# Two orders of first loads, a gate done one unit early and a split in two: an edit to a mixture-of-experts residual kernel

## The chip, the core and the metric

The kernel runs on one core of one Trainium2 chip. The metric is the device time of one execution in microseconds (us), lower is better. TensorE is the matrix engine (PE; PEld is its weight load), VectorE is DVE, ScalarE is ACT, GpSimd is POOL, and SyncE (SP) only issues DMAs here. ScalarE issues a few as well.

## The reference

Input x has 4 batches of 512 rows of 256 columns. Four stages each add a residual:

```python
x = x + L0(x, cond_8, ...)   # gated MLP: 2 of 8 experts per batch (top 2 of softmax(cond)), plus a shared one; inner size 1024
x = x + L1(x, cond_8, ...)   # gated MLP of 1 expert (argmax), inner size 512, silu, with biases
x = x + L2(x, cond_8, ...)   # x @ (sum_g y_g * weight_g * mask)^T + bias
x = x + L3(x, cond_8, ...)   # x @ W_base^T + b_base + 2 * LoRA mixed over 8 experts
# inside L0, per expert:
h = gelu(x @ gate) * (x @ up)        # [512, 1024], in 8 chunks of 128 columns here
out += weight * (h @ down)
```

All of it is in float32.

## The kernel before

Every float32 operand of a matmul is split in two parts, high (rounded) and low (the rest), and a product is three matmuls: high by high, high by low, low by high. So TensorE's work is long runs of 128x512 matmuls, three per product. ScalarE makes most high parts (an `ACT.Copy` to the rounded type), VectorE the low parts (a subtraction), and both also turn gate and up into the hidden (Gelu, multiply).

A chunk of an expert (an "own" hidden) is: gate and up on TensorE (`gate_or_up`, 6 matmuls each, into banks bank_a and bank_b), Gelu of bank_a on ScalarE (`activate`, L719), the product with bank_b on VectorE (`hidden`, L1029 or L1031), the high part (`hidden_hi`, L727), the low part (`hidden_lo`, L1037), and then on TensorE the down (`down`, L1695 to L1699), six matmuls of which the last two need the low part. The down of one chunk comes after the gate and up of the next.

The shared expert's chunks are done for two batches at once, in "units": units 0 to 5 for batches 0 and 1 during the end of batch 0, units 6 to 13 for batches 2 and 3 (`b == JOINT`) during the end of batch 2. A unit is seven products (`pair_product_of`, L1928 to L1930) on sums of weights and of x, with copies of banks by ScalarE (L814, L829, L834) and additions by VectorE (L1504, L1519, L1535) between them, and one own hidden woven in. The weights of a unit are split by `pair_main_hi` (gate and up L785, down L787) and `pair_main_lo` (L1484), their sums by `pair_sums` (L1472 to L1477) and `pair_sums_hi` and `_lo` (L791, L1489). `first_unit_end` is the end of unit 0.

The order on each engine is written out by hand and the engines meet only at semaphores. `PIECE_ORDER` is the order in which SyncE loads pieces of weights (two chunks each, four DMAs) into three raw slots. `load_piece` waits until the piece before in its slot has been split (`split_lo`, or `pair_w_lo` for a piece of a unit). Between pieces SyncE also loads the next x (`load_x`, L528) and the three weights of L1 (`first_l1`, L517).

At the start SyncE issues the two column halves of x of batch 0, up's first block, the second chunk's gate and up, and the first two down blocks (L533 to L541). ScalarE issues gate's first block and, later, gate's and up's blocks for x's second half (L996). TensorE transposes x (L1882), ScalarE rounds it (L999), VectorE makes high and low parts of the weights (`first_parts`, L1634 and L1636; `first_down_parts`, L1625 and L1627) and x's low parts (L1642). `first_gate_up` is the first chunk on TensorE (L1715 to L1721).

## Time and profile before

| | us |
|---|---|
| median of 3 runs | 482.12 (481.70, 482.12, 482.14) |
| the profiled execution | 480.59 |
| its span, first to last instruction | 478.9 |
| TensorE busy | 474.0 |
| VectorE busy | 395.2 |
| ScalarE busy | 275.8 |
| GpSimd busy | 36.2 |

The times in the profile are of one execution, counted from the first instruction of its span; the runs' times include what lies around the span. An engine's busy time is the sum of its operations, and a matmul's end is modelled, so the starts of matmuls tell more than their busy time. The chain of work that ended last follows, from the last instruction back, what released each step; in it a matmul has the time to the next step and not its own duration. In the other rows a bracket gives how long the engine sat idle before the operation and what ended that.

### The profile page before, as it was taken

Reading aid. Unit: us, or ns where it says so; the run is one execution under the profiler, and the core shown is the slowest. Engines: PE = TensorE matmul, PEld = TensorE weight load, DVE = VectorE, ACT = ScalarE, POOL = GpSimd, SP = SyncE. Lnnn points to the kernel's source line nnn. Section 1 sums busy time; section 2 is a strip of 40 time slices with the busy share of each in tenths; the row PEclk is TensorE's granted clock in tenths of the full one; section 3 lists DMA queues with packets and bytes.
Section 4 is the critical chain, followed back from the end, with each engine's and each line's share of the span. In section 5 each row is a group of like instructions: output and inputs, shape, how many; then the busy total and the mean of one; then the engine's idle time right before and its main releaser. Section 6 shows DMA issues by size and latency. Waiting matters only on the chain.

```text
span 478.9 us, 6821 instructions
## 1 busy us (share of the span) xinstructions
PE 474.0 (99%) x2164; PEld 394.1 (82%) x2164; DVE 395.2 (83%) x688; ACT 275.8 (58%) x453; POOL 36.2 (8%) x63
## 2 busy tenths in 40 slices
PE   8999999999999999999999999999999999999997
PEld 6888878888888888888888888888888888888886
DVE  6789888888987897889988889898887799965465
ACT  5667586665554663465647466676665365545332
POOL 2753200000100000200000020000001000000000
PEclk9999999999999999999999999999999999999999
DMA  6979981413287263324480062404059324000002
GB/s 181 228 221 264 155 142 61 132 34 100 69 148 160 47 148 93 110 69 130 101 165 0 2 175 69 131 1 131 1 119 206 74 66 131 3 1 1 0 1 88
DMA packets 112971, 47.35 MB, mean 99 GB/s; under 512 B 66504, under 2 KB 111704, under 8 KB 112936
## 3 DMA queue, kind: packets, MB, share of 16 engines
q1 hardware_dynamic: 109584, 41.24, 35.2%
q0 software_dynamic: 2624, 5.23, 4.9%
q10 hardware_dynamic: 728, 0.46, 0.3%
q8 instruction: 17, 0.28, 0.3%
q14 instruction: 18, 0.15, 0.1%
HBM read 44.81 MB, written 2.10 MB: 98 GB/s over the span
## 4 chain that ended last, share of the span: by engine, by line
PE 98%; DMA 1%; SPq 0%; DVE 0%; DVEq 0%; issue 0%
PE bank_a L1671 8%; PE bank_a L1672 8%; PE bank_a L1673 8%; PE bank_b L1673 8%; PE bank_b L1672 8%; PE bank_b L1671 8%; PE out L1699 4%; PE out L1695 4%; PE out L1696 4%; PE tail L1699 4%; PE tail L1695 4%; PE tail L1696 4%; PE bank_a L1928 3%; PE bank_a L1930 3%; PE bank_a L1929 3%; PE out L1673 2%
## 5 line engine op out<-in xcount | busy, mean ns | idle before, releaser
L727 ACT ACTIVATE hid_hi<-hid 128x512 fp32r<-128x512 f32 x84 | 53.1, 632 | 77.8 <-DVE hid L1029 45.5
L1037 DVE TENSOR_TENSOR hid_lo<-hid,hid_hi 128x512 fp32r<-128x512 f32 x84 | 57.7, 687 | 17.3 <-ACT hid_hi L727 17.2
L1029 DVE SCALAR_TENSOR_TENSOR hid<-bank_b,mine,hid 128x512 f32<-128x512 f32 x64 | 47.6, 744 | 20.9 <-PE bank_b L1673 19.8
L719 ACT ACTIVATE hid<-bank_a 128x512 f32<-128x512 f32 x68 | 40.4, 594 | 41.7 <-PE bank_a L1673 39.6
L1018 DVE TENSOR_TENSOR res_lo<-raw,res_hi 128x768 fp32r<-128x768 f32 x36 | 34.2, 950 | 1.7 <-ACT res_hi L706 1.7
L706 ACT ACTIVATE res_hi<-raw 128x768 fp32r<-128x768 f32 x36 | 30.2, 839 | 1.1 <-DMA raw<-in_L_cond_skill_down 0.9
L1671 PE MATMUL bank_a<-x_hi,res_hi 128*128 128x512 f32 x74 | 28.9, 391 | 0.0
L1018 DVE TENSOR_TENSOR w_lo<-raw,w_hi 128x768 fp32r<-128x768 f32 x30 | 28.5, 951 | 0.4 <-ACT w_hi L706 0.4
L1672 PE MATMUL bank_a<-x_lo,res_hi 128*128 128x512 f32 x74 | 28.8, 390 | 0.0
L1673 PE MATMUL bank_a<-x_hi,res_lo 128*128 128x512 f32 x74 | 28.8, 389 | 0.0
L1672 PE MATMUL bank_b<-x_lo,res_hi 128*128 128x512 f32 x73 | 28.4, 389 | 0.0
L1671 PE MATMUL bank_b<-x_hi,res_hi 128*128 128x512 f32 x73 | 28.4, 389 | 0.0
L1673 PE MATMUL bank_b<-x_hi,res_lo 128*128 128x512 f32 x73 | 28.4, 389 | 0.0
L706 ACT ACTIVATE w_hi<-raw 128x768 fp32r<-128x768 f32 x30 | 25.1, 837 | 1.1 <-DMA raw<-in_L_cond_skill_down 1.1
L1671 PE MATMUL bank_a<-x_hi,w_hi 128*128 128x512 f32 x60 | 23.4, 390 | 0.0
L1672 PE MATMUL bank_a<-x_lo,w_hi 128*128 128x512 f32 x60 | 23.4, 390 | 0.0
L1673 PE MATMUL bank_a<-x_hi,w_lo 128*128 128x512 f32 x60 | 23.3, 389 | 0.0
L1671 PE MATMUL bank_b<-x_hi,w_hi 128*128 128x512 f32 x60 | 23.3, 389 | 0.0
L1672 PE MATMUL bank_b<-x_lo,w_hi 128*128 128x512 f32 x60 | 23.3, 389 | 0.0
L1673 PE MATMUL bank_b<-x_hi,w_lo 128*128 128x512 f32 x60 | 23.3, 389 | 0.0
L846 ACT ACTIVATE c<-bank_a 128x512 f32<-128x512 f32 x14 | 8.4, 599 | 23.9 <-PE bank_a L1930 23.9
L1928 PE MATMUL bank_a<-x_hi,w_hi 128*128 128x512 f32 x56 | 22.0, 393 | 0.0
(355 smaller groups left out, 1321.4 us busy)
## 6 DMA issues: line engine op xcount, KB each, us to landing
raw<-in_L_cond_skill_down SPq DMA_DIRECT2D x64, 128.0 KB, 3.2
raw<-in_L_cond_skill_gate SPq DMA_DIRECT2D x31, 256.0 KB, 3.1
raw<-in_L_cond_skill_up SPq DMA_DIRECT2D x31, 256.0 KB, 3.3
raw<-in_L_cond_shared_down SPq DMA_DIRECT2D x18, 128.0 KB, 3.6
raw<-in_L_cond_shared_gate SPq DMA_DIRECT2D x8, 256.0 KB, 3.3
raw<-in_L_cond_shared_up SPq DMA_DIRECT2D x8, 256.0 KB, 3.5
early<-in_L_cond_weight POOLq DMA_DIRECT2D x2, 1024.0 KB, 7.3
raw_gate<-in_L_cond_W_gate SPq DMA_DIRECT2D x16, 128.0 KB, 3.1
```

The source lines that it names most:

```text
L706: nc.scalar.activation(split_slots(b, i)[0], own_raw(b, i), ACT.Copy).then_inc(split_hi, 1)
L719: nc.scalar.activation(hid[:, tile_of(g)], bank_a[tile_of(g)][:, :], func, **kw).then_inc(act_ready, 1)
L727: nc.scalar.activation(hid_hi[:, tile_of(g)], hid[:, tile_of(g)], ACT.Copy).then_inc(hid_hi_ready, 1)
L1018: nc.vector.tensor_tensor(lo, own_raw(b, i), hi.bitcast(F32), ALU.subtract).then_inc(split_lo, 1)
L1029: ins = nc.vector.scalar_tensor_tensor(tile, bank, weight, tile, ALU.mult, ALU.mult)
L1037: nc.vector.tensor_tensor(hid_lo[:, tile], hid[:, tile], hid_hi[:, tile].bitcast(F32), ALU.subtract).then_inc(hid_lo_ready, 1)
L1671: nc.tensor.matmul(out, w_hi_, v_hi, start=start, stop=False)
L1672: nc.tensor.matmul(out, w_hi_, v_lo, start=False, stop=False)
L1673: return nc.tensor.matmul(out, w_lo_, v_hi, start=False, stop=stop)
L1695: nc.tensor.matmul(banks[:, j, :], hi[:, 4 + j], hid_hi[:, tile], start=start, stop=False)
L1696: nc.tensor.matmul(banks[:, j, :], lo[:, 4 + j], hid_hi[:, tile], start=False, stop=False)
L1699: ins = nc.tensor.matmul(banks[:, j, :], hi[:, 4 + j], hid_lo[:, tile], start=False, stop=stop)
```

## The change

- In the first loads, SyncE issues gate's and up's blocks for x's second half right behind that half; ScalarE no longer issues them. The two first down blocks are issued by ScalarE, each behind its rounding of a half of x, and no longer by SyncE.
- VectorE makes the parts of the first down block after the first hidden, and those of the second after the first hidden's low part.
- SyncE loads x of batch 1 after piece own 6 instead of own 4, and W_up of L1 after piece own 14 instead of before it.
- In unit 0 (`first_unit_end`) TensorE does the gate of unit 1's own hidden at the end; unit 1 leaves it out at its old place and does its first down group ahead of product 4.
- In unit 6 (joint unit 0 of batches 2 and 3) ScalarE rounds the down blocks of the next unit behind its copy L834 instead of ahead of L829, and VectorE makes their low part behind L1519 instead of ahead of it.

```diff
--- before.py
+++ after.py
@@ -531,15 +531,12 @@
             for k in range(KD):
                 cols = slice(k * P, (k + 1) * P)
                 sp.dma_start(x_nat[:, 0, :, cols], x_rows[0][:, :, cols]).then_inc(x0_in[k], 16)
-                if k == 0:
-                    sp.dma_start(raw[:, raw_slot(0), 2, 0:P], shared[1][0:P, 0:P]).then_inc(first_in[0], 16)
+                for n, w in ((0, shared[0]), (2, shared[1])):
+                    if (k, n) != (0, 0):
+                        sp.dma_start(raw[:, raw_slot(0), n + k, 0:P], w[k * P:(k + 1) * P, 0:P]).then_inc(first_in[k], 16)
             for n, w in ((0, shared[0]), (2, shared[1])):
                 sp.dma_start(raw[:, raw_slot(0), n:n + 2, P:2 * P],
                              w.rearrange("(k p) i -> p k i", p=P)[:, :, P:2 * P]).then_inc(second_in, 16)
-            for c in range(2):
-                cols = slice(c * P, (c + 1) * P)
-                sp.dma_start(raw[:, raw_slot(0), 4:6, cols], shared[2][cols, :].rearrange("p (j d) -> p j d", j=KD))\
-                  .then_inc(first_down_in[c], 16)
             def first_l1(n):
                 sp.wait_ge(*((l3_turn, 2), (l3_lo, 1))[n % 2])
                 load_l1(sp.value_load(opcode_index(0), min_val=0, max_val=E - 1), *l1_weights[n])
@@ -560,12 +557,13 @@
                 if kind == "own" and own_skill >= 0 and own_skill % MLP_CHUNKS == 0:
                     rows = skill_rows(b, own_skill // MLP_CHUNKS)
                 load_piece(j, *(rows if kind == "own" and own_skill >= 0 else shared))
-                if (kind, b, c) == ("own", 0, 4):
+                if (kind, b, c) == ("own", 0, 6):
                     load_x(1)
                 if (kind, b, c) == ("own", 0, 12):
                     first_l1(0)
                 if (kind, b, c) == ("joint", 0, 4):
                     first_l1(1)
+                if (kind, b, c) == ("own", 0, 14):
                     first_l1(2)
                 if (kind, b, c) == ("own", 1, 6):
                     sp.wait_ge(turn_f, 3 * C1)
@@ -773,6 +771,17 @@
 
             def pair_main_hi(b, m):
 
+                pair_gates_hi(b, m)
+                pair_down_hi(b, m)
+
+            def pair_down_hi(b, m):
+
+                blocks, _, _ = pair_raw(b, m)
+                wait(act, pair_down, 2 * (PAIRED[b] + m - 2))
+                nc.scalar.activation(w_hi_blocks[:, down_blocks(b, m)], blocks[:, 4:6], ACT.Copy).then_inc(pair_w_hi, 1)
+
+            def pair_gates_hi(b, m):
+
                 unit = PAIRED[b] + m
                 blocks, landed, count = pair_raw(b, m)
                 act.wait_ge(landed, count)
@@ -783,8 +792,6 @@
                 else:
                     act.wait_ge(pair_product, PRODUCTS * (unit - 1))
                 nc.scalar.activation(w_hi_blocks[:, main_blocks(m)], blocks[:, 0:4], ACT.Copy).then_inc(pair_w_hi, 1)
-                wait(act, pair_down, 2 * (unit - 2))
-                nc.scalar.activation(w_hi_blocks[:, down_blocks(b, m)], blocks[:, 4:6], ACT.Copy).then_inc(pair_w_hi, 1)
 
             def pair_sums_hi(b, m):
                 act.wait_ge(pair_w_sum, SUMS * (PAIRED[b] + m + 1))
@@ -818,6 +825,8 @@
                 nc.scalar.activation(first_copy[b], first_copy[b], ACT.Gelu_apprx_tanh).then_inc(pair_gelu, 1)
                 if last:
                     split(b + 1, 0)
+                elif (b, m) == (JOINT, 0):
+                    pair_gates_hi(b, m + 1)
                 elif unit:
                     pair_main_hi(b, m + 1)
                 if (b, m) == (JOINT, 1):
@@ -832,6 +841,8 @@
                 activate(b, n, ACT.Gelu_apprx_tanh)
                 act.wait_ge(pair_product, PRODUCTS * unit + 4)
                 nc.scalar.activation(high_sum, bank_y[b][:, :], ACT.Copy).then_inc(pair_copy, 1)
+                if (b, m) == (JOINT, 0):
+                    pair_down_hi(b, m + 1)
                 if not last:
                     pair_sums_hi(b, m + 1)
                     split(b, own + 1)
@@ -992,11 +1003,12 @@
             nc.scalar.activation(expo[:, :], logits[:, :], ACT.Exp, bias=neg_max[:, :],
                                  accum_out=zsum[:, :]).then_inc(exp_done, 1)
             nc.scalar.activation(spare[0:B, 2:3], ones[:, 0:1], ACT.Gelu_apprx_tanh)
-            for n, name in ((1, "gate"), (3, "up")):
-                act.dma_start(raw[:, raw_slot(0), n, 0:P], t["L0_cond_shared_" + name][P:2 * P, 0:P]).then_inc(first_in[1], 16)
             for k in range(KD):
                 act.wait_ge(x0_turned, k + 1)
                 nc.scalar.activation(x_hi[:, k, 0:S], tail[:, k, :], ACT.Copy).then_inc(x_hi_ready, 1)
+                rows = slice(k * P, (k + 1) * P)
+                act.dma_start(raw[:, raw_slot(0), 4:6, rows], t["L0_cond_shared_down"][rows, :].rearrange("p (j d) -> p j d", j=KD))\
+                   .then_inc(first_down_in[k], 16)
             act.wait_ge(second_in, 32)
             nc.scalar.activation(res_hi[:, 1, 0:4], raw[:, raw_slot(0), 0:4, P:2 * P], ACT.Copy).then_inc(second_hi, 1)
             first_head()
@@ -1327,8 +1339,9 @@
                         dve.wait_ge(mine_staged, 1)
                     hidden(0, i, weight=mine[:, skill_of(0, i):skill_of(0, i) + 1] if i >= SHARED else None)
                     if i == 0:
+                        first_down_parts(0)
+                        hidden_lo(0, i)
                         first_down_parts(1)
-                        hidden_lo(0, i)
                     if i + SPLIT_AHEAD <= UNIT_AT[0]:
                         split(0, i + SPLIT_AHEAD)
                     if i:
@@ -1476,10 +1489,11 @@
                 dve.wait_ge(pair_w_sum, done + 3)
                 nc.vector.tensor_tensor(sums[:, 3], sums[:, 1], blocks[:, 1], ALU.add).then_inc(pair_w_sum, 1)
 
-            def pair_main_lo(b, m):
+            def pair_main_lo(b, m, which=(0, 1)):
 
                 blocks, _, _ = pair_raw(b, m)
-                for n, (part, place) in enumerate(((blocks[:, 0:4], main_blocks(m)), (blocks[:, 4:6], down_blocks(b, m)))):
+                for n in which:
+                    part, place = ((blocks[:, 0:4], main_blocks(m)), (blocks[:, 4:6], down_blocks(b, m)))[n]
                     dve.wait_ge(pair_w_hi, PARTS * (PAIRED[b] + m) + n + 1)
                     nc.vector.tensor_tensor(w_lo_blocks[:, place], part, w_hi_blocks[:, place].bitcast(F32), ALU.subtract)\
                         .then_inc(pair_w_lo, 1)
@@ -1507,7 +1521,7 @@
                     pair_hidden_lo(b, m - 1, 1)
                 if not last:
                     pair_sums(b, m + 1)
-                    pair_main_lo(b, m + 1)
+                    pair_main_lo(b, m + 1, (0,) if (b, m) == (JOINT, 0) else (0, 1))
                 else:
                     split(b + 1, 0)
                 if (b, m) == (JOINT, 1):
@@ -1517,6 +1531,8 @@
                 dve.wait_ge(pair_product, PRODUCTS * unit + 5)
                 dve.wait_ge(pair_copy, COPIES * unit + 3)
                 nc.vector.tensor_tensor(high_sum, bank_x[b][:, :], high_sum, ALU.add).then_inc(pair_sum, 1)
+                if (b, m) == (JOINT, 0):
+                    pair_main_lo(b, m + 1, (1,))
                 if not last:
                     pair_sums_lo(b, m + 1)
                     split(b, own + 1)
@@ -1652,7 +1668,6 @@
             dve.wait_ge(second_hi, 1)
             nc.vector.tensor_tensor(res_lo[:, 1, 0:4], raw[:, raw_slot(0), 0:4, P:2 * P], res_hi[:, 1, 0:4].bitcast(F32), ALU.subtract)\
                 .then_inc(second_lo, 1)
-            first_down_parts(0)
             first_head()
             for m in range(UNITS[0]):
                 pair_unit(0, m)
@@ -1951,6 +1966,10 @@
                 pair_product_of(b, 0, 5)
                 nc.tensor.matmul(bank[:, :], lo[:, 3], v_hi(1), start=False, stop=True).then_inc(b_ready, 1)
                 pair_product_of(b, 0, 6)
+                following = UNIT_AT[b] + 1
+                pe.wait_ge(split_lo, splits_done(b, following))
+                pe.wait_ge(act_ready, hiddens_before(b) + n + 1)
+                gate_or_up(b, hidden_of(b, following), 0, split_slots(b, following), v_hi, v_lo)
 
             def pair_unit(b, m):
 
@@ -1974,12 +1993,15 @@
                 pair_product_of(b, m, 2)
                 pe.wait_ge(split_lo, splits_done(b, own))
                 wait_pair_free(b, n)
-                gate_or_up(b, n, 0, weights, *x_k)
+                if unit != 1:
+                    gate_or_up(b, n, 0, weights, *x_k)
                 pe.wait_ge(pair_sum, 3 * unit + 1)
                 pair_product_of(b, m, 3)
+                if unit == 1:
+                    pair_down_of(b, m - 1, 0)
                 pe.wait_ge(pair_copy, COPIES * unit + 2)
                 pair_product_of(b, m, 4)
-                if m:
+                if unit > 1 and m:
                     pair_down_of(b, m - 1, 0)
                 if unit == 0:
                     return first_unit_end(b, n, weights, *x_k)
```

## Rows read from the trace of the kernel before

**Rows 1.** The page: busy us, share, instructions; granted clock in 40 slices.
```profile
PE 474.0 (99%) x2164; PEld 394.1 (82%) x2164; DVE 395.2 (83%) x688; ACT 275.8 (58%) x453; POOL 36.2 (8%) x63
...
PEclk9999999999999999999999999999999999999999
```

**Rows 2.** The chain in order of time, 0 to 13: start us, us, what.
```profile
1.93 4.25 DMA early<-in_x
...
9.21 0.30 PE bank_a L1721
...
9.74 0.37 PE bank_a L1671
```

**Rows 3.** Timeline 0 to 22: start us, us, engine, line, operation, tiles, [idle before <-releaser].
```profile
7.60 0.29 DVE L1634 CAST res_hi<-raw 128x256 fp32r<-128x256 f32 x1 [1.17 <-DMA raw<-in_L_cond_shared_up]
...
9.55 0.60 ACT L719 ACTIVATE hid<-bank_a 128x512 f32<-128x512 f32 x1 [1.51 <-PE bank_a L1721]
...
10.18 0.69 DVE L1031 TENSOR_TENSOR hid<-bank_b,hid 128x512 f32<-128x512 f32 x1
...
10.79 0.28 DVE L1625 CAST res_hi<-raw 128x256 fp32r<-128x256 f32 x1
...
11.57 0.69 DVE L1037 TENSOR_TENSOR hid_lo<-hid,hid_hi 128x512 fp32r<-128x512 f32 x1
...
12.31 0.96 DVE L1018 TENSOR_TENSOR w_lo<-raw,w_hi 128x768 fp32r<-128x768 f32 x1
...
13.86 0.39 PE L1671 MATMUL bank_a<-x_hi,w_hi 128*128 128x512 f32 x1
```

**Rows 4.** DMA queues, 5.5 to 6.2: packets, MB, share of 16 engines.
```profile
q10 hardware_dynamic: 168, 0.08, 39.9%
```

**Rows 5.** Line L533 (the two halves of x), 0 to 12.
```profile
DMA to landing us min/median/max: 3.0/3.6/4.2
```

**Rows 6.** DMA issues 3.1 to 4.8: count, KB each, median us to landing.
```profile
raw<-in_L_cond_shared_down SPq DMA_DIRECT2D x2, 128.0 KB, 4.2
```

**Rows 7.** The chain in order of time, 63 to 69.
```profile
64.43 0.33 PE bank_a L1928
...
65.25 0.50 PE bank_b L1928
...
67.13 0.66 PE out L1699 x2
```

**Rows 8.** Timeline 57 to 82, SyncE's queue, VectorE and TensorE.
```profile
61.90 4.70 SPq L517 DMA_DIRECT2D raw_up<-in_L_cond_W_up  x4
...
68.00 1.39 SPq L493 DMA_DIRECT2D raw<-in_L_cond_skill_down  x2
...
71.28 0.69 DVE L1519 TENSOR_TENSOR xs<-bank_a,xs 128x512 f32<-128x512 f32 x1 [0.33 <-PE bank_a L1930]
...
73.50 0.96 DVE L1018 TENSOR_TENSOR res_lo<-raw,res_hi 128x768 fp32r<-128x768 f32 x1 [0.93 <-ACT res_hi L706]
...
74.37 0.43 DVE L1049 STREAM_TRANSPOSE out_sb<-raw_up 128x256 f32<-128x256 f32 x1
...
77.81 0.68 DVE L1037 TENSOR_TENSOR hid_lo<-hid,hid_hi 128x512 fp32r<-128x512 f32 x1
...
78.77 0.63 PE L1699 MATMUL out<-hid_lo,res_hi 128*128 128x512 f32 x2
```

**Rows 9.** Line L517, 61.5 to 70.5 (the four DMAs of W_up).
```profile
DMA to landing us min/median/max: 4.2/4.4/4.6
```

**Rows 10.** The chain in order of time, 279 to 281.
```profile
280.12 0.42 PE bank_a L1928
```

**Rows 11.** Timeline 278 to 288, ScalarE and SyncE's queue.
```profile
279.10 0.40 ACT L787 ACTIVATE w_hi<-raw 128x256 fp32r<-128x256 f32 x1
...
280.29 0.39 SPq L490 DMA_DIRECT2D raw<-in_L_cond_shared_gate  x1
...
287.87 0.62 ACT L785 ACTIVATE w_hi<-raw 128x512 fp32r<-128x512 f32 x1
```

## The prediction

> **What bounds the kernel now.** I read the page first: TensorE is busy 474.0 us, 99% of the span of 478.9, and its granted clock is full in every slice [rows 1]. Work removed from another engine is therefore worth nothing by itself; only time in which TensorE's next matmul comes late can be won. The chain in order of time shows where that is, because a 128x512 matmul that nothing delays stands there with 0.23 us, so a longer piece is a gap. Three places matter here. At the start, the second half of x is in flight for 4.25 us, until 6.18, with TensorE waiting at the end of it, and two later pieces last 0.30 and 0.37 instead of 0.23 [rows 2]. Between unit 0 and unit 1 of batch 0 three pieces last 0.33, 0.50 and 0.66 (the last is a pair, normally 0.45) [rows 7]. In unit 0 of the joint batches 2 and 3 one lasts 0.42 [rows 10].
>
> The reader should see how small the prize is: 0.21 + 0.58 + 0.19 = 0.98 us of late matmuls, and the wait for x. All other matmuls follow one another at 0.23.
>
> **Part 1: batch 0, unit 0 into unit 1.** The change puts the six matmuls of unit 1's gate (6 x 0.227 = 1.36 us) ahead of unit 1's first product, and takes them out further down; it also moves the first down group of unit 1 ahead of product 4. Nothing is added or removed on TensorE. The gaps come from TensorE being close behind: product 0 waits for ScalarE's second Gelu, product 1 for VectorE's sum L1535, and the last pair of the down for hid_lo L1037; the late pieces of [rows 7] are L1928 on bank_a, L1928 on bank_b and L1699, in that order. With 1.36 us of other work in front, each of these waits ended before TensorE arrives, the widest gap being 0.27. The gate needs its weights split by then and the bank read by ScalarE's Gelu of the previous hidden, both over before the last product of unit 0 is. So the gain is 0.10 + 0.27 + 0.21 plus 0.02 in which the chain shows only issue, **0.60 us**.
>
> What is late next? Product 4 of unit 1 now comes after the down group (1.36 us), where the gate had been: 0.69 later than before once the 0.60 are taken off, so VectorE's L1519, which waits for it, goes from 71.28 to about 71.97 [rows 8]. Behind it stand L1519 and the sums' low part with 0.6 each (the step from one such operation to the next, as from L1031 to L1625 in [rows 3]), the split L1018, 0.87 to the first transpose L1049, and from there 3.44 to hid_lo L1037 [rows 8]. In the kernel before this queue lost 0.93 us to the split's late weights (L1018 at 73.50), which are loaded sooner in the new one (part 2), so L1018 moves from 73.50 to about 73.2 and L1037 from 77.81 to about 77.50. With its 0.68 it ends at 78.18. TensorE, 0.60 earlier, wants it at 78.17 instead of 78.77 [rows 8]. That is a tie, and I charge what the smallest late piece of [rows 7] costs, **0.10**; bounds 0 (the tie falls well) and 0.2.
>
> **Part 2: two pieces loaded sooner.** The sync queue issued W_up from 61.90 for 4.70 us and only then the piece of own 14, whose last two issues stand at 68.00 to 69.39 [rows 8]. Now own 14 goes first, from about 61.3 when its slot is free, and lands over 4 us sooner; the wait of 0.93 at L1018 goes. Alone that would be worth nothing, as TensorE did not wait there; it is what lets part 1 keep its gain. What it is moved past: own 14's four issues take 2.8 us (66.60 to 69.39), so W_up's four go out at about 64.6 to 69.3, the last at about 68.8, and with 4.4 us from issue to landing [rows 9] they are complete near 73.3 instead of 70.3. The transposes L1049 want them at about 74.06 (0.3 ahead of the 74.37 of [rows 8]). Margin 0.8, cost nothing. Own 6 likewise goes ahead of the four loads of the next x. It is wanted later than it arrives in both orders and TensorE had no gap there; x lands near 22.5 and is turned at about 23: cost nothing, again with under 1 us of cover. The nearest row for its landing is again the 4.4 of [rows 9]; VectorE has idle time behind that transpose.
>
> **Part 3: joint unit 0.** The rounding of the down blocks (L787, 0.40 us) stood ahead of the copy L829 for which product 4 waits [rows 10, 11]. It moves behind the next copy, so L829 starts about 0.35 earlier, and the 0.42 piece becomes 0.23: gain **0.19 us**. The same 0.40 and a like operation of VectorE's now stand in front of the sums' rounding, the next split and hidden, which come about 0.25 later. Both engines have idle time at the end of the unit, and ca's 12 half-width matmuls lie there on TensorE before it wants anything of them: cost nothing, 0.1 if that cover is gone. One queue is held by it: the sync queue reloads that raw slot when the down's low part is done, 280.29 before, about 281.95 now [rows 11]. With 1.6 us to its last issue and the 4.2 to 4.4 to landing of [rows 6, 9] it is complete near 287.9 by them, when ScalarE wants it (287.87 [rows 11]); with nothing else in flight I expect it sooner, and cost nothing. A few tenths late would fall on ScalarE's idle time, not on TensorE's.
>
> **Part 4: the start.** x's second half is the last thing TensorE waits for at 6.2. What changes for it is company: gate and up of the second half of the rows were issued by ScalarE at 3.2 and 3.6 and moved from 5.5 on, with x's last packets; in 5.5 to 6.2 their queue q10 took 39.9% of the engines' time [rows 4]. Now they follow x on its own queue. x landed at 6.18. If q10's part of the 0.7 us is given back on the last engines, it lands 0.2 to 0.3 sooner; if they were held by something else, it lands as before. The bounds are 0 and 1.2, the latter if the second half took the 3.0 us from issue to landing that the first half took, and not 4.2 [rows 5]. I take **0.20**, nearest to the row of that very stretch. Second, these pieces are there sooner: VectorE waited 1.17 us for them [rows 3]. With them in time x_lo is not late (0.07 of [rows 2]) and neither is res_lo L1653 (0.14).
>
> Against it stands VectorE's order. The first down part moves from ahead of the first hidden (where VectorE had free time, since hidden L1031 waits for ScalarE's L719) to behind it. Working from L719: it starts at 9.55 before, 9.47 now with x as before. To L1031 0.63, to the first down part 0.61, to hid_lo 0.78, to the second down part 0.61, to the split L1018 0.78, its length 0.96 and 0.05 to TensorE [rows 3]: 13.89. TensorE began the third gate at 13.86 [rows 3], and had 0.54 us in hand over L1018; it would be there at 13.6 now. So the 0.21 are lost to a new wait, with the same 0.10 for a matmul that had to wait on top: a loss of **0.13** net (13.89 + 0.10 against 13.86), bounds a gain of 0.2 and a loss of 0.3. The down blocks, which ScalarE issues near 5.2 and 7.1, are wanted at 10.7 and 12.1; at 4.2 us to landing, which they took on the sync queue [rows 6], they are there. Their issuing on ScalarE's queue costs 2 x 0.65 us by estimate (1.39 for two such on the sync queue, [rows 8]); the first lies in its wait for x, the second beside its own rounding, and the rounding L1001 behind it stays ahead of VectorE's need.
>
> On this the Trainium skill has a rule that cuts both ways (DMA: Bandwidth & Descriptors, "Issuing engines are not separate DMA queues"): loads started by different engines end up on the same 16 DMA engines and interleave, so a second issuing engine saves only issue time. By this rule x's last packets lose time to q10 in the old order, and [rows 4] agree; and the down blocks on ScalarE's queue will equally cut into the skill pieces. If the page were taken to mean that total bytes alone count and x gains nothing, the sum below would be 0.56 instead of 0.76, which lies inside the forecast's range.
>
> **The sum.** 0.60 - 0.10 + 0.19 + 0.20 - 0.13 = 0.76 us. The profiled execution took 480.59 us with a span of 478.9, so it would become 479.8 with a span of 478.1. The median of the runs is 482.12, 1.5 above the profiled one; I take the same 0.76 off it: **481.36**.
>
> **The rivals.** (a) x's company costs more than I think, and its second half lands nearly as fast as its first. Everything behind L719 shifts with it; at 0.5 to 0.9 instead of 0.2 the sum is 1.1 to 1.5, time about 480.8. For: the 3.0 us of the first half. Against: q10 moved nothing before 5.5. (b) VectorE's queue eats the gains: L1037 in unit 2 comes 0.3 late, the new wait at the third gate is 0.3 long and x does not move; 0.60 - 0.30 + 0.19 - 0.30 = 0.2, time 481.9. For: both places are ties. (c) Slower: W_up lands late. It now stands behind another piece, and the transposes stand in VectorE's queue ahead of the steps that TensorE's unit 2 needs. Slack is 0.8 up to 74.06 and about 0.15 more; each further us is lost. From a landing at 75.0 the sum is zero, from 75.9 the kernel is slower by 1 us, time 483.1. The 4.4 us to landing would have to become 7; the four of [rows 9] lie at 4.2 to 4.6. (d) The change doesn't do what it says: the gaps reappear one operation further, each with its restart, sum 0, time 482.1.
>
> **How the numbers follow.** Forecast 0.52, (a) 0.26, (b) 0.12, (c) 0.05, (d) 0.05. A fifth of a per cent is 0.96 us here, about what a measurement of this kernel can tell from no change. Faster by more than that: (a) and a part of the forecast's upper edge, 0.34. Within: 0.60. Slower by more: 0.06. Range 480.6 to 482.3: it takes in (a), (b), (d), the bounds of parts 1 and 4 and the 0.44 us by which the runs of before lie apart (481.70 to 482.14).
>
> **What would show it.** In the changed kernel's chain the pieces after 64 us should all be 0.23, the pair near 78.2 perhaps 0.5; product 4 of joint unit 0 likewise 0.23. The third gate (first matmul on w_hi, near 13.7) should show a wait for VectorE's w_lo. x's landing should come at 5.7 to 6.2 and L1634's wait of 1.17 should be gone. The sum is wrong if x moves by over 0.4, if transposes L1049 wait for W_up, or if a product in units 1 to 3 waits for VectorE for over 0.2.

## The result and the profile after

| | before | after |
|---|---|---|
| median of 17 runs each, same chip | 482.00 us | 479.61 us |
| all times | 480.46 to 482.47 | 479.39 to 481.66 |
| profiled execution, its span | 480.59, 478.9 | 480.29, 478.6 |

The ratio is 0.9974, 95% interval 0.9963 to 0.9986: faster, by 0.14 to 0.37%. The median fell by 2.4 us, while the two profiled executions lie only 0.3 apart. Both halves of that need explaining, and the list of times shows where to start. The times of the kernel before form two groups. Over all the comparisons of this study it ran 127 times: 57 times at 479.98 to 480.87 (median 480.42), 67 times above 481.5 (median 482.11), and 3 times near 481.2. The changed kernel ran 15 times at 479.39 to 480.29 (median 479.57) and twice near 481.6. So there are two gains: 0.85 us between the lower groups, and a rarer upper group, 1.7 us above the lower. The forecast of 481.36 started from a median of three runs (481.70 to 482.14), all of which lay in the upper group. The fall of 2.4 between the medians is the larger because one median falls in the upper group and the other in the lower: the means of the same 17 and 17 runs differ by 1.7 (481.62 and 479.94), and against the mean of all 127 (481.35) the gain is 1.4.

The page of the changed kernel, busy us and the granted clock in 40 slices, against [rows 1]:

```profile
PE 474.1 (99%) x2164; PEld 395.4 (83%) x2164; DVE 395.1 (83%) x688; ACT 275.7 (58%) x453; POOL 36.2 (8%) x63
...
PEclk9999999999999999999999999999999999999999
```

The bound is the same. The chain in order of time (start us, us, what), first the start, against [rows 2]:

```profile
1.93 3.77 DMA early<-in_x
...
5.75 1.11 PE tail L1897 x4
6.87 0.43 PE bank_a L1730
7.29 0.33 PE bank_b L1730
7.62 0.23 PE bank_a L1733
...
14.03 0.50 PE bank_a L1686
14.53 0.23 PE bank_a L1687
```

x's second half is there 0.48 sooner. But then the four transposes take 1.11 (in most other profiles of this study 0.66) and the next two matmuls 0.43 and 0.33 instead of 0.23. None waits for data behind x: until about 7.4 TensorE works at the lower of its two clock levels (1.2 GHz; a matmul at 0.43 is near twice 0.23). 0.45 + 0.20 + 0.10 = 0.75 us went there. The page's clock row doesn't show it, because a stretch for which the trace keeps no clock record is counted there as full. The first record, of the full level, begins at 7.38 in this trace and at 5.04 in the one of before, and the pace of the matmuls changes at the same times. That is why this profile is only 0.3 us shorter; other executions of the same start show 0.66 and 0.23 throughout (below). The third gate waits: its first matmul has 0.50 instead of 0.23.

Between the units and in unit 2, against [rows 7]:

```profile
65.91 0.23 PE bank_a L1688
66.14 0.23 PE bank_a L1943
...
66.82 0.23 PE bank_b L1943
...
68.40 0.45 PE out L1714 x2
...
78.62 0.66 PE out L1714 x2
```

And joint unit 0, against [rows 10]:

```profile
280.02 0.23 PE bank_a L1943
```

What TensorE's weight loads waited for (engine, line, releaser: us in total, times, longest):

```profile
PEld tail L1897 <- DMA early<-in_x: 0.6, 1, 0.6
PEld bank_a L1686 <- DVE w_lo L1030: 0.5, 1, 0.5
PEld out L1714 <- DVE hid_lo L1049: 0.4, 1, 0.4
```

The three gaps after 64 are gone, the one at 280 too; the pair at 78.62 has a new gap of 0.20, behind hid_lo. Timeline of SyncE's queue, ScalarE and VectorE, against [rows 8, 11]:

```profile
62.34 1.72 SPq L490 DMA_DIRECT2D raw<-in_L_cond_skill_gate  x1
...
64.76 1.38 SPq L493 DMA_DIRECT2D raw<-in_L_cond_skill_down  x2
66.92 3.01 SPq L517 DMA_DIRECT2D raw_up<-in_L_cond_W_up  x4
...
71.60 0.85 ACT L704 ACTIVATE res_hi<-raw 128x768 fp32r<-128x768 f32 x1
...
73.50 0.95 DVE L1030 TENSOR_TENSOR res_lo<-raw,res_hi 128x768 fp32r<-128x768 f32 x1
74.37 0.44 DVE L1061 STREAM_TRANSPOSE out_sb<-raw_up 128x256 f32<-128x256 f32 x1
...
77.81 0.68 DVE L1049 TENSOR_TENSOR hid_lo<-hid,hid_hi 128x512 fp32r<-128x512 f32 x1
...
281.81 0.39 SPq L490 DMA_DIRECT2D raw<-in_L_cond_shared_gate  x1
...
287.77 0.62 ACT L794 ACTIVATE w_hi<-raw 128x512 fp32r<-128x512 f32 x1
```

Own 14 is issued ahead of W_up, the split L1030 has no wait, the transpose stands directly behind it, and ScalarE at 287.77 waits for nothing. Own 14's last DMA starts at 65.55 and lands 3.1 later, near 68.7; that ScalarE rounds it only at 71.60 is its own order of work. W_up's last starts at 69.35 and lands 2.9 later, near 72.2.

### The profile page after: what moved, and what is told of

Read it like the earlier page. It is cut to its first block, busy times and chain, and to the rows that moved or that the text cites. A ratio compares the mean times of both kernels' runs of the same rounds, so it can differ in the third digit from the quotient of the medians.

```text
span 478.6 us, 6822 instructions
## 1 busy us (share of the span) xinstructions
PE 474.1 (99%) x2164; PEld 395.4 (83%) x2164; DVE 395.1 (83%) x688; ACT 275.7 (58%) x453; POOL 36.2 (8%) x63
## 4 chain that ended last, share of the span: by engine, by line
PE 98%; DMA 1%; SPq 0%; DVE 0%; DVEq 0%; issue 0%
PE bank_a L1686 8%; PE bank_a L1687 8%; PE bank_a L1688 8%; PE bank_b L1686 8%; PE bank_b L1687 8%; PE bank_b L1688 8%; PE out L1714 4%; PE out L1710 4%; PE out L1711 4%; PE tail L1711 4%; PE tail L1710 4%; PE tail L1714 4%; PE bank_a L1943 3%; PE bank_a L1944 3%; PE bank_a L1945 3%; PE out L1688 2%
## 5 line engine op out<-in xcount | busy, mean ns | idle before, releaser
L1030 DVE TENSOR_TENSOR res_lo<-raw,res_hi 128x768 fp32r<-128x768 f32 x36 | 34.2, 950 | 0.8 <-ACT res_hi L704 0.8
L1030 DVE TENSOR_TENSOR w_lo<-raw,w_hi 128x768 fp32r<-128x768 f32 x30 | 28.5, 950 | 0.0
L1686 PE MATMUL bank_a<-x_hi,w_hi 128*128 128x512 f32 x60 | 23.5, 392 | 0.0
L1687 PE MATMUL bank_a<-x_lo,w_hi 128*128 128x512 f32 x60 | 23.4, 390 | 0.0
L1944 PE MATMUL bank_a<-x_lo,w_hi 128*128 128x512 f32 x56 | 21.9, 390 | 0.0
```

The costliest lines, as they stand in the source:

```text
L1030: nc.vector.tensor_tensor(lo, own_raw(b, i), hi.bitcast(F32), ALU.subtract).then_inc(split_lo, 1)
L1686: nc.tensor.matmul(out, w_hi_, v_hi, start=start, stop=False)
L1687: nc.tensor.matmul(out, w_hi_, v_lo, start=False, stop=False)
```

## The experiments

In each, "before" is the kernel before on the same chip. The times are twelve per kernel; the profiled execution is one of them.

**One half of the change each.** The start alone (first loads, VectorE's order, own 6 ahead of x of batch 1), on the kernel before:

```diff
-                if k == 0:
-                    sp.dma_start(raw[:, raw_slot(0), 2, 0:P], shared[1][0:P, 0:P]).then_inc(first_in[0], 16)
+                for n, w in ((0, shared[0]), (2, shared[1])):
+                    if (k, n) != (0, 0):
+                        sp.dma_start(raw[:, raw_slot(0), n + k, 0:P], w[k * P:(k + 1) * P, 0:P]).then_inc(first_in[k], 16)
...
-                if (kind, b, c) == ("own", 0, 4):
+                if (kind, b, c) == ("own", 0, 6):
                     load_x(1)
...
                     if i == 0:
-                        first_down_parts(1)
+                        first_down_parts(0)
                         hidden_lo(0, i)
+                        first_down_parts(1)
```

> The kernel before with the change's first loads alone (first pieces on the sync queue, down blocks by ScalarE, VectorE's new order of the first down parts, x of batch 1 after own 6); nothing of units 0, 1 and 6. Two theories of the measured 2.4 us between the medians (482.0 and 479.6), of which the gaps that are gone explain 0.6. Theory A (clock): TensorE waits for x's second half for a shorter time and its clock is then at the high level sooner in most executions, which at the low level costs up to twice the time of each of the first matmuls: this kernel's median is 1.2 to 2 us under the kernel before. Theory B (gaps only): x 0.47 sooner less the new wait of 0.3 at the third gate: 0.1 to 0.3 us under it. The profile shows the wait at the third gate again (about 0.3), and the three gaps near 64 us as before.

Measured: median 480.51, ratio 0.9985 (0.9969 to 1.0001). Eight times at 480.04 to 480.85, then 481.32 (the profiled one), 481.39, 481.76, 482.18. The median is 1.15 under the 481.66 of before, short of the 1.2 to 2 of theory A and far from the 0.1 to 0.3 of theory B; the interval of the ratio just reaches 1.

The units alone (gates and down groups between the units, the joint unit's down blocks, own 14):

```diff
+                if (kind, b, c) == ("own", 0, 14):
                     first_l1(2)
...
-                gate_or_up(b, n, 0, weights, *x_k)
+                if unit != 1:
+                    gate_or_up(b, n, 0, weights, *x_k)
...
+                if unit == 1:
+                    pair_down_of(b, m - 1, 0)
```

> The other half: the kernel before with the gate of unit 1 done in unit 0, W_up behind own 14, and the down blocks' rounding of joint unit 0 moved; first loads as before. Both theories: the profile loses the gaps at 64 (0.60) and 280 (0.19) and shows a new one of 0.2 near 78, so 0.6 us less. Theory A: the median is 0.6 under the kernel before, with its spread of 2 us between executions unchanged. Theory B: this half carries most of the gain, 0.6 or more.

Measured: median 480.88, ratio 0.9991 (0.9974 to 1.0008). Six times at 479.72 to 480.57, six at 481.18 to 481.67: both groups are still there. Against before in the same comparison the lower one is 0.3 lower (medians 479.92 and 480.26) and the upper one 0.6 (481.42 and 482.05). So filling the gaps gives up to the 0.6 that was expected, and leaves the upper group as frequent as it was. With the units alone W_up was issued from 68.44, 1.5 later than in the changed kernel; its last DMA started near 70.9 and took 2.9 to 3.2 to land, which is when VectorE's first transpose began (73.85). VectorE stood idle for 0.2 ahead of it, and product 1 of unit 2 came 0.24 late. Chain of that kernel:

```profile
76.27 0.47 PE bank_b L1945
...
78.11 0.65 PE out L1716 x2
```

**More dummy work between the halves of x.** FILL is the number of dummy multiplications that TensorE does while it waits for x's second half.

```diff
-FILL = 2
+FILL = 4
```

On the kernel before: 

> The kernel before with 4 filling matmuls instead of 2 between the two halves of x, so that TensorE is busy to about 6.1 us of the 6.2 at which x's second half is there. Theory A: the idle time of 1.25 us goes to 0.4, the clock is high sooner in more executions, the median comes down by 1 to 1.6 us to the fastest runs of the kernel before (480.5). Theory B: nothing waits less; no change, or up to 0.2 us more where x lands before the fillers end.

Measured: 480.97, ratio 1.0002 (0.9985 to 1.0019); seven times at 480.32 to 480.99, 481.44, and four at 482.17 to 482.81. The fall of 1 to 1.6 that theory A asked for did not come. But in the profile the wait was not closed either: the clock had risen (record from 4.76), so the dummy work was over early, and x came late in this execution.

```profile
4.66 0.69 PE L2053 MATMUL out<-xs_hi 128*128 128x128 f32 x4
6.44 0.66 PE L1882 MATMUL tail<-ident,early 128*128 128x128 f32 x4 [1.10 <-DMA early<-in_x]
```

On the changed kernel: 

> The changed kernel with 4 filling matmuls instead of 2. In its profile x's second half landed at 5.71, the fillers would end near 5.9. Theory A: fewer executions over 479.7; median equal to the changed kernel's or up to 0.2 us under it, the idle saved being set against 0.1 to 0.2 of lateness. Theory B: 0.2 us more than the changed kernel, 2.2 under the kernel before.

Measured: 479.71, ratio 0.9964 (0.995 to 0.9979), all twelve at 479.46 to 480.37. No time lies in the upper group, but six of twelve lie above 479.7, no smaller a share than the seven of 17 of the changed kernel, where theory A expected fewer. Its profiled execution (480.20) again shows the late clock, with TensorE busy nearly until x came:

```profile
5.85 1.12 PE tail L1897 x4
6.96 0.43 PE bank_a L1730
7.39 0.27 PE bank_b L1730
```

Here 0.70 us went to the lower level, so a late clock rise costs an execution about 0.7 us, and more dummy work did not bring it sooner in this one. I now tried another theory (C): the upper group comes from pieces that land late behind loads in small packets.

**One piece each, on the kernel before.** Own 14 ahead of the third block of W_up:

```diff
                     first_l1(1)
+                if (kind, b, c) == ("own", 0, 14):
                     first_l1(2)
```

> The kernel before with one move: piece own 14 (the last expert piece of unit 2) is loaded ahead of the third and last block of W_up instead of behind it. Theory C (the times of the kernel before that lie near 482 come from pieces that land late behind 128-byte packets; own 14 behind W_up is the one that matters): the times stay near 480.2 to 480.6 in nearly all executions, the median falls by 1 us or more (ratio near 0.9975), and the gaps at units 0 to 1 stay as they were. Theory C2 (own 6 behind x of batch 1 is the one that matters): times spread over both levels as before, ratio 0.999 to 1.0. Theory B (only the filled gaps count): ratio 1.000.

Measured: 480.41, ratio 0.9991 (0.9976 to 1.0005); eight at 479.95 to 480.54, none near 481.2, four at 481.83 to 482.20.

Own 6 ahead of x of batch 1:

```diff
-                if (kind, b, c) == ("own", 0, 4):
+                if (kind, b, c) == ("own", 0, 6):
                     load_x(1)
```

> The kernel before with one move: piece own 6 is loaded ahead of x of batch 1 instead of behind it. Theory C (own 14 matters): both levels of time as before, near 480.4 and 482.1, ratio 0.999 to 1.001. Theory C2 (own 6 matters): the upper level is gone, the median falls by 1 us or more. If neither this run nor the one of own 14 loses its upper level, theory C falls, or it takes both moves.

Measured: 481.17, ratio 1.0007 (0.9993 to 1.002); six at 480.28 to 480.76, six at 481.58 to 482.38.

The changed kernel with the third block of W_up ahead of own 14 again:

```diff
-                if (kind, b, c) == ("own", 0, 14):
                     first_l1(2)
```

> The changed kernel with one move undone: the last block of W_up is loaded ahead of piece own 14 again. Theory C: the upper level is back, about 1.7 us above the lower, in about half of the executions; the lower stays near 479.5; median 480 to 481, ratio near 0.9985. Theory B: nothing changes against the changed kernel, ratio near 0.9965 to 0.997.

Measured: 480.16, ratio 0.9982 (0.9967 to 0.9998); eleven at 479.42 to 480.79 (two of them near 480.8), one at 482.78. The upper group is not back, against theory C. But the ratio is not the 0.9965 to 0.997 of theory B either: the eleven (median 480.14) lie only 0.2 under the lower group of before in the same comparison (480.35). In the profile ScalarE waited 1.11 for own 14, and product 1 of unit 2 came 0.21 late:

```profile
76.11 0.44 PE bank_b L1942
```

So with the gaps filled, the place of own 14 matters in the lower group; by how much, one comparison does not say.

The kernel before, unchanged, for its profile: 

> The kernel before once more, with a profile only, to see an execution near 482. Theory C: where the profiled time is near 482, the first product of unit 2 near 76.5 shows a gap of 1 us or more ended by a chain that goes back to own 14's DMA, and ScalarE waited over 1 us for it; where it is near 480.5 no such gap. Theory A (clock at the start): the matmuls behind the turn of x step at 0.21 instead of 0.11 us in the slower one.

Measured: 481.19, one of the rare times between the groups, and it shows what made this one. ScalarE, VectorE, and the chain:

```profile
73.37 0.85 ACT L706 ACTIVATE res_hi<-raw 128x768 fp32r<-128x768 f32 x1 [2.20 <-DMA raw<-in_L_cond_skill_down]
...
74.25 0.96 DVE L1018 TENSOR_TENSOR res_lo<-raw,res_hi 128x768 fp32r<-128x768 f32 x1 [2.21 <-ACT res_hi L706]
75.13 0.44 DVE L1049 STREAM_TRANSPOSE out_sb<-raw_up 128x256 f32<-128x256 f32 x1
```
```profile
75.13 1.09 DVE out_sb L1049 x3
76.22 0.63 DVE hid L1029
76.85 0.61 DVE xs L1535
...
77.51 0.50 PE bank_b L1928
```

Own 14 landed so late that ScalarE waited 2.20 for it instead of 0.92, VectorE's queue came late, and product 1 of unit 2 waited: 1.08 from one matmul to the next instead of 0.23, and 0.19 more at the pair behind it. This execution took 0.6 us more than the profiled one of before, though x landed sooner in it. The start alone showed the same at 481.32 (ScalarE 2.21, and 1.08 between the matmuls). In the profiles with own 14 behind W_up ScalarE waited 0.92, 0.35, 0.85, 0.32, 1.11, 2.20 and 2.21: two of seven cost TensorE a microsecond, and the one with 1.11 the 0.21 above. Among the timed executions such times are rarer, 3 of 127 of the kernel before lie near 481.2, so two in seven is no measure of how often. That is a part of the gain, of unknown size, but not the upper group.

**Both pieces, and the dummy work once more.** Both moves on the kernel before:

```diff
-                if (kind, b, c) == ("own", 0, 4):
+                if (kind, b, c) == ("own", 0, 6):
                     load_x(1)
...
+                if (kind, b, c) == ("own", 0, 14):
                     first_l1(2)
```

> The kernel before with both pieces moved: own 6 ahead of x of batch 1 and own 14 ahead of the third block of W_up, with the first loads as before. Theory C in its last form (each late piece costs alone, so both must be moved): at most 1 of 12 times above 481.5, median near 480.4, ratio near 0.998. Theory A2: 4 to 7 of 12 above 481.5 as with own 14 alone (4 of 12), ratio 0.999 to 1.0; only the times near 481.2 are missing.

Measured: 480.62, ratio 0.9997 (0.9983 to 1.001); seven at 480.23 to 480.63, five at 481.74 to 481.92. Theory C has fallen as the cause of the upper group: with both pieces early it is about as frequent (5 of 12, against 14 of 29 of before in the same comparison).

The kernel before with eight dummy multiplications (FILL = 8): 

> The kernel before with FILL 8 in place of 2: six more dummy multiplications on TensorE between the two halves of x, so that it is busy until about the time at which the second half lands (6 x 0.21 us at the low clock from 5.1, to 6.3; x turned at 6.22). Theory A2 (the level near 482 is an execution in which TensorE's clock rises some 3 us later, because it stood idle for 1.0 to 1.3 us while it waited for x): at most 1 of 12 times above 481.5, all others 480.2 to 481.2, ratio near 0.9985. Theory C (late pieces on the DMA queue): about half of the times above 481.5 as in the kernel before, ratio 1.000 or 0.0005 above it.

Measured: 480.49, ratio 0.9989 (0.9973 to 1.0005); ten at 480.16 to 480.70, two at 481.83 and 482.69. One more than was expected at most, but two of twelve where 14 of 29 runs of before in the same comparison lay above 481.5; a difference of that size can be chance. The lower group stayed: TensorE was busy until x came.

```profile
4.66 1.65 PE L2053 MATMUL out<-xs_hi 128*128 128x128 f32 x8
6.15 0.63 PE L1882 MATMUL tail<-ident,early 128*128 128x128 f32 x4
```

The changed kernel with none (FILL = 0): 

> The changed kernel with FILL 0 in place of 2: TensorE stands idle for 1.1 us instead of 0.86 while it waits for the second half of x, and nothing else is changed. Theory A2: the level 1.7 us above the lower comes back, in 3 or more of 12 executions (times near 481.3 to 481.8), with the lower still at 479.4 to 480.3. Theory C: no time above 481.2 but one or two of 12, as in the changed kernel, ratio as there (0.9965 to 0.9975).

Measured: 479.67, ratio 0.9978 (0.9963 to 0.9994); nine at 479.49 to 479.88, and 481.04, 481.37, 481.82. Theory A2 had asked for three or more such times, but the changed kernel itself had two of 17, so the count decides nothing. TensorE's idle time here (the row's end: idle before, releaser) was the longest of all profiles of this start, but its clock had risen early (record from 4.14): the transposes of both halves of x took 0.67 and 0.66 (in the changed kernel 1.06 and 1.11).

```profile
4.05 0.67 PE L1897 MATMUL tail<-ident,early 128*128 128x128 f32 x4
5.90 0.66 PE L1897 MATMUL tail<-ident,early 128*128 128x128 f32 x4 [1.19 <-DMA early<-in_x]
```

**The changed kernel, meant to be better:** FILL 4, and the first down block's split ahead of the first hidden.

```diff
-FILL = 2
+FILL = 4
...
                     if i == 0:
-                        first_down_parts(0)
                         hidden_lo(0, i)
...
+            first_down_parts(0)
             first_head()
```

> The changed kernel with FILL 4 in place of 2, and VectorE's split of the first down block (two operations, 0.28 and 0.42 us) moved into its idle 1.5 us ahead of the first hidden (it ends a subtraction at 8.86 and waits until 10.36 in the changed kernel). Theory: the third gate (14.03) no longer waits for w_lo, which saves the 0.30 us of that gap; at most 1 or 2 of 12 times lie above 481; the other times at 479.15 to 480.1 instead of the 479.46 to 480.37 of the kernel with FILL 4 alone; ratio near 0.9955 to 0.997. Rival 1: the next step behind the third gate is late by as much, and the 0.30 us don't appear at the end (lower times at 479.5 again). Rival 2 (theory C): FILL does nothing, and half of the times lie 1.7 us above the others.

Measured: 479.59, ratio 0.9965 (0.9953 to 0.9978), all twelve at 479.39 to 480.05. No time in the upper group, but the lower group did not move, and the third gate still lasts 0.50. VectorE shows why:

```profile
9.70 0.69 DVE L1043 TENSOR_TENSOR hid<-bank_b,hid 128x512 f32<-128x512 f32 x1 [0.50 <-ACT hid L717]
11.09 0.69 DVE L1049 TENSOR_TENSOR hid_lo<-hid,hid_hi 128x512 fp32r<-128x512 f32 x1 [0.70 <-ACT hid_hi L725]
11.70 0.29 DVE L1640 CAST res_hi<-raw 128x256 fp32r<-128x256 f32 x1
12.02 0.43 DVE L1642 TENSOR_TENSOR res_lo<-raw,res_hi 128x256 fp32r<-128x256 f32 x1
12.36 0.95 DVE L1030 TENSOR_TENSOR w_lo<-raw,w_hi 128x768 fp32r<-128x768 f32 x1
```

The first part had filled the 0.70 in which hid_lo waits for ScalarE's hid_hi, and cost nothing there. What delays w_lo is the second part, which stands behind hid_lo. In the kernel before it was the second part that filled that wait. The move freed the right place and left the wrong operation behind it; putting the second part there, as soon as its block has landed, was not tried.

## Why the prediction was right and where it was wrong

The two medians differ by three times the 0.76 of the sum, 479.61 lies 1.0 below the range's lower end (480.6), and by the ratio of 0.9974 "within 0.2%", given 0.60, did not come true; the interval, 0.9963 to 0.9986, leaves that open. By its steps:

- **The sum was right in size.** Between the lower groups the gain is 0.85 us over all runs of before, 1.04 against the five of the same comparison. The error was to subtract it from 482.12 after noting that this lay 1.5 above the profiled execution. Subtracted from the profiled execution it gives 479.8, 0.2 from the measured median; that the profiled execution of the changed kernel took 480.29 is the late clock (below). The 1.5 was named and not explained: it was the distance of two groups, of which the three runs showed one.
- **Part 1**, 0.60: confirmed, all three gaps are gone. The new wait was foreseen at its place, hid_lo ending in a tie, and measured 0.2, the upper of its bounds, instead of 0.10. It was there in every profile with the units filled.
- **Part 2, own 14: mis-sized.** "Alone that would be worth nothing, as TensorE did not wait there" was true of the one profile read and false of two in seven, where it cost about 1 us. The wait of 0.93 at L1018 was a sign that the landing of this piece decides there; the margin behind it was smaller than its spread (0.3 to 2.2). The landing itself came nearly as forecast, near 68.7 against 72.6 before: 3.9 sooner, where over 4 was forecast, as its first issue took 1.72 us in SyncE's queue. That it is "what lets part 1 keep its gain" is borne out by the kernel with W_up first, where product 1 came 0.21 late. W_up landed near 72.2, 2.1 ahead of its transpose, where a margin of 0.8 was forecast; it lost its margin in the kernel with the units alone, at a price of 0.24: rival (c) was real, small, and did not decide.
- **Part 3**, 0.19: confirmed. The reload began at 281.81 (forecast 281.95), and nobody waited for it.
- **Part 4, x's second half**: 0.48 sooner in this pair of profiles, against 0.20; by the prediction's own sign (over 0.4) its sum would be wrong. But x's time in flight varies from run to run. In the profiles whose chain shows it, those of the old start have 4.25, 4.46, 3.94, 4.13 and 3.67, those of the new one 3.77, 3.80, 3.87, 3.92, 3.62 and 3.83: medians 4.13 and 3.82, a gain of 0.3. In the three other profiles of the old start it landed after 4.1, 3.7 and 4.0, which makes the gain 0.2. The two ranges overlap, so the size is rough. By the rule of the Trainium skill (DMA: Bandwidth & Descriptors, "Issuing engines are not separate DMA queues") that loads of different issuing engines interleave on the same engines, x had to gain when its company moved behind it; the medians agree, and speak against the reading that total bytes alone count. The wait at the third gate came as worked out: 4.30 us behind ScalarE's first Gelu (9.73 to 14.03) against the 4.42 of the sum, a gap of 0.30 in place of the 0.21 of [rows 2]. The net loss is 0.09, not 0.13. With measured terms the sum is 0.60 - 0.20 + 0.19 + 0.30 - 0.09 = 0.80, or 0.70 with x's gain at 0.2, against the 0.85 between the lower groups.
- **What was not in the sum: the clock.** The prediction read the clock row as full in every slice, and put no term on the rise. In the profile after, 0.75 us of the start's gain went to matmuls at the lower level. The changed kernel's lower group itself shows it: 479.39 to 479.67 ten times and 479.97 to 480.29 five times, and the two profiles with a late rise took 480.29 and 480.20, while those of its variants with an early one took 479.54 (FILL 4 and the moved split), 479.61 (W_up first) and 479.65 (FILL 0).
- **What was not in the sum: the upper group.** The executions above 481.5 fell from 67 of 127 to 2 of 17. Every kernel with the old start kept them (own 14: 4 of 12; own 6: 6; both: 5; units alone: 6, there at 481.2 to 481.7). Those with the new start and FILL 2 or 4 have few: 2 of 17, 1, 0 and 0 of 12; the start alone has 2 near 482 and 2 near 481.3, of which one is own 14's. So the upper group goes with the old start: 5 of 65 executions with the new start and FILL 2 or 4 lie above 481.5. The gaps and the two pieces alone did not take it away. That the start alone does so rests on one comparison, 2 of 12 above 481.5 or 4 of 12 above 481.3, and which part of the start it is, the order of the loads or VectorE's order, no run separated. More dummy work seems to thin the group, 67 of 127, 4 and 2 of 12 for FILL 2, 4 and 8 on the old start, though neither twelve is clear of chance by itself in its own comparison. That less brings some back, 3 of 12 for FILL 0 on the new start, is not shown.

**What stays open** is what an upper execution is, and with it the larger part of the fall in the median. That dummy work seems to thin it out points at TensorE's clock: 1.7 us would be a clock that rises some microseconds later still than in the profile after. It is argued, not shown. None of the 14 profiled executions lies in the upper group, though about half of the eight with the old start should, so the profile may itself keep the group away. The length of TensorE's idle time in front of x's second half can't be all of it either: from the start of the last matmul in front of it to the transposes it was 1.25 in before and 0.75 with own 14 alone, which had four upper times, and longest, 1.46, with FILL 0 on the new start, which had three.

## What to carry to other kernels

List the times before reading one profile: where they form groups, a median of three is one group's, and the sum from a profile belongs to the group of that profile. A wait for a DMA on an engine that is off the path is worth pricing by its spread over several profiles, since one with 0.9 us of wait and no gap can have a gap of a microsecond in another execution. And when an operation is moved out of another's wait, ask which one ought to take its place.

## What the runs showed of the hardware

- TensorE's clock rises at the start at a different moment in each execution. The trace's record of the full level begins at 4.14 us, in the first transposes of x, in the changed kernel with FILL 0, at 4.4 to 5.9 in ten other profiles, and only at 7.38 and 7.33 in the changed kernel itself and with FILL 4, where TensorE had been busy nearly all the time since 1.2. (The profile of the last kernel has no such record.) The pace of the transposes, 0.21 us from one to the next before and 0.11 behind it, changes at the same moments. The Trainium skill (TensorE: Matmul & The Clock Gate, Part 1) has the chip's watch on TensorE run free of the kernel's start, so that the moment differs by execution; these traces agree that it differs. By the two parts of the changed kernel's lower group (medians 479.53 and 480.12) the late rise costs 0.6 us.
- The same DMAs, in the same order, landed with a spread that was larger than the gains argued about: x's second half 3.67 to 4.46 us in flight with the old start, and ScalarE's wait for own 14 between 0.32 and 2.21.
